# A graph layer with residual and layer norm: seven products for piece 7 of the first pair

### What is the reference?

```python
# x (4096, 256), adj (4096, 4096), t (1,), weight (256, 256), all float32
def reference(x, adj, t, weight):
    ts = t[0]
    support = x @ weight
    gnn = (1.0 - ts) * support + ts * (adj @ support)
    return _layernorm(x + gnn, axis=-1)      # eps 1e-5, no scale and no shift
```

### What was edited?

Piece 7 of the first pair joins the pieces with seven products; the first pair then has four of them and not three. The x forms of piece 7 are made in the first pair in either kernel, since the second, third and fourth pairs use them.

```diff
 FORMED = (3, 5, 7, 9, 11, 13)
-SEVEN = ((9, 11, 13), FORMED, FORMED, (3, 5, 7, 9, 11))
+SEVEN = ((7, 9, 11, 13), FORMED, FORMED, (3, 5, 7, 9, 11))
```

The order of instructions that follows from it on VectorE, in steps 6 and 7 of the first pair:

```diff
   x_forms(7)
+  form_sums(0, 7)          # L395, L398, L401
   low(0, 6)                # L420
   x_low(7), f_low(7)
   low(0, 7)                # L420
+      low part of the sums # L425
   x_low(8)
   x_forms(9), form_sums(0, 9), low(0, 8)
```

### What does the profiler show before the change?

One profiled execution on the slowest core, in us unless ns is written; L12 is line 12 of the kernel. 1 busy time (PEld: TensorE's weight loads), 2 busy tenths in 40 slices (PEclk: granted clock), 3 DMA queues, 4 the chain that ended last, 5 costly groups with the idle time before them and its releaser, 6 DMA issues.

```text
span 375.9 us, 4240 instructions
## 1 busy us (share of the span) xinstructions
PE 365.5 (97%) x1698; PEld 303.6 (81%) x1698; DVE 317.2 (84%) x354; ACT 201.7 (54%) x187; POOL 0.2 (0%) x4
## 2 busy tenths in 40 slices
PE   8999999999999999999999999999999999999991
PEld 4878888788898888888898888888889888887990
DVE  4978799999989988858999998985998998959274
ACT  4776567742636786544524587555162578634012
POOL 0000000000000000000000000000000000000000
PEclk9999999999999999999999999999999999999997
DMA  7999865668363785586535577659326468580002
GB/s 215 399 414 375 330 228 194 208 247 303 136 253 139 268 316 175 213 312 228 223 122 191 221 291 295 220 187 377 144 98 235 157 264 335 224 304 31 2 0 112
DMA packets 18867, 84.42 MB, mean 225 GB/s; under 512 B 2208, under 2 KB 2720, under 8 KB 10656
## 3 DMA queue, kind: packets, MB, share of 16 engines
q1 hardware_dynamic: 17696, 79.70, 57.8%
q10 hardware_dynamic: 1152, 4.46, 3.1%
HBM read 79.95 MB, written 4.19 MB: 224 GB/s over the span
## 4 chain that ended last, share of the span: by engine, by line
PE 89%; DVE 4%; DMA 3%; SPq 2%; ACT 1%; issue 0%; ACTq 0%; DVEq 0%
PE banks L642 83%; PE banks L712 5%; DMA adj_raw<-adj_cols 3%; PE banks L747 2%; SPq L222 2%; DVE adj_lo L420 1%; DVE z L462 1%; ACT adj_hi L271 1%; SPq L208 1%; ACT rows_x L319 0%; DVE rows_x L623 0%; DVE stats L515 0%; DVE adj_sum L471 0%; DVE adj_sum L466 0%; DVE adj_sum L476 0%
## 5 line engine op out<-in xcount | busy, mean ns | idle before, releaser
L420 DVE TENSOR_TENSOR adj_lo<-adj_raw,adj_hi 128x2048 fp32r<-128x2048 f32 x61 | 138.9, 2286 | 20.2 <-ACT adj_hi L271 15.3
L642 PE MATMUL banks<-adj_hi,x_hi 128*128 128x512 f32 (+1 forms) x400 | 153.9, 385 | 1.2 <-DVE adj_lo L420 1.0
L642 PE MATMUL banks<-adj_lo,x_hi 128*128 128x512 f32 (+1 forms) x400 | 153.1, 383 | 0.0
L642 PE MATMUL banks<-adj_hi,x_lo 128*128 128x512 f32 (+1 forms) x400 | 153.1, 383 | 0.0
L271 ACT ACTIVATE adj_hi<-adj_raw 128x2048 fp32r<-128x2048 f32 x41 | 78.2, 1914 | 47.5 <-PE banks L642 22.2
L642 PEld LDWEIGHTS banks<-adj_hi,x_hi 128*128 128x128 f32 x400 | 75.2, 188 | 17.1 <-issue 1.7
L642 PEld LDWEIGHTS banks<-adj_hi,x_lo 128*128 128x128 f32 x400 | 75.2, 188 | 14.7
L642 PEld LDWEIGHTS banks<-adj_lo,x_hi 128*128 128x128 f32 x400 | 75.2, 188 | 14.5
L273 ACT ACTIVATE adj_hi<-adj_raw 128x1024 fp32r<-128x1024 f32 x20 | 21.2, 1060 | 33.0 <-PE banks L642 31.7
L279 ACT ACTIVATE adj_hi<-adj_sum 128x1536 fp32r<-128x1536 f32 x20 | 29.8, 1489 | 15.7 <-PE banks L642 15.7
L425 DVE TENSOR_TENSOR adj_lo<-adj_sum,adj_hi 128x1536 fp32r<-128x1536 f32 x20 | 35.0, 1752 | 1.7 <-ACT adj_hi L279 1.7
(11 more groups left out here) (67 smaller groups left out, 276.5 us busy)
## 6 DMA issues: line engine op xcount, KB each, us to landing
adj_raw<-adj_cols SPq DMA_DIRECT2D x61, 1024.0 KB, 4.9
rows_x<-x_rows SPq DMA_DIRECT2D x31, 256.0 KB, 6.2
z<-x_cols SPq DMA_DIRECT2D x16, 256.0 KB, 5.2
adj_raw<-adj_cols SPq DMA_DIRECT2D x12, 256.0 KB, 6.7
out<-rows_x ACTq DMA_DIRECT2D x3, 1024.0 KB, 4.1
out<-rows_x ACTq DMA_DIRECT2D x1, 512.0 KB, 2.6
out<-rows_x ACTq DMA_DIRECT2D x2, 256.0 KB, 2.0
rows_x<-x_rows ACTq DMA_DIRECT2D x2, 128.0 KB, 4.7
```

The source lines that it names most:

```text
L420: nc.vector.tensor_tensor(adj_lo[:, s, :, :], adj_raw[:, n % RAW, :, :], adj_hi[:, s, :, :].bitcast(F32), ALU.subtract).then_inc(lo_made, 1)
L642: mm = nc.tensor.matmul(ps, wp, ap[:, s, b, cols], start=(first and i == 0), stop=(last and i == 2))
```

### How fast was the old version?

| | |
|---|---|
| time, median of 3 | 377.88 us |
| profiled execution: its time, its span | 377.67 us, 375.9 us |
| TensorE matmul busy | 365.5 us, 97% of the span |
| VectorE busy | 317.2 us, 84% |
| ScalarE busy | 201.7 us, 54% |
| mean granted TensorE clock | 0.995 of full speed |
| the chain that ended last, by engine | PE 89%, DVE 4%, DMA 3%, SPq 2%, ACT 1% |

### Did it help?

Run time went up by 0.76%.

| | before | after |
|---|---|---|
| time, median (7 runs each) | 377.88 us (377.38 to 379.48) | 380.77 us (380.51 to 381.75) |
| ratio | | 1.0076, 95% interval 1.0060 to 1.0092 |
| profiled execution: time, span | 377.67, 375.9 us | 381.75, 380.0 us |
| TensorE matmul busy | 97% | 96% |
| VectorE busy | 317.2 us | 321.0 us |

The kernel is slower by 2.9 us in the medians and by 4.1 us between the two profiled executions. The profiled execution of the changed kernel was the slowest of its seven (381.75 us; the other six took 380.51 to 381.11 us), that of the kernel before took 377.67 us, 0.2 us less than its median.

The account below looks back on a forecast made before the run. TensorE was taken to bound 23.49 to 71.36 us, VectorE also at piece 12. Piece 7's landing 35.14 + 2.59 + 7.52 + 1.67 put piece 9's first sum at 46.92, 4.12 us later: 377.88 + 4.1 = 382.0 us, range 380.7 to 383.0.

Parts of the forecast that it names:

- There is no slack at piece 12: At the start of piece 12: VectorE writes its low part until 71.31 us, just as TensorE has done piece 11.
- VectorE's added work: On VectorE in the first pair: three sums of piece 7, 2.59 us, and the low part of the sums, 1.67 us.
- Where the work stands: Sums ahead of piece 6's low part: VectorE idles until piece 7 lands (35.14 us), then has no gap to piece 12.
- TensorE's saved 0.68 us: One product of three matmuls less on TensorE; the 0.68 us turns into waiting at pieces 6, 8, 10 and 12.
- Behind piece 12 the delay stays: After piece 12: TensorE has the same work as before, so the 4.1 us delay lasts to the end.
- The sum, 4.1 us: First sum of piece 9 starts at 46.92 for 42.80 us; TensorE at piece 12 is late by the same 4.1 us.
- The way to the other side: VectorE's idle time before 42.80 us and the four-slot ring swallow all extra work: 377.2 us; no chance of its own given.

### Why was the prediction right, and which term was too large?

**The main cause.** TensorE cannot start a piece (256 columns of adj) before VectorE has written its low part, the operand minus its rounded high part. The change adds four VectorE operations in a stretch of the first pair where VectorE, and not TensorE alone, sets the pace, and puts three of them, the sums of the blocks of piece 7, behind a load that has not landed, ahead of the low part of piece 6. With these operations alone, TensorE's work left as it was, the kernel took 380.72 us; the changed kernel took 380.77 and 380.67 us in its two series, the kernel before 377.88 and 378.07 us.

**There is no slack at piece 12.** The prediction read from the timeline that VectorE has the low part of piece 12 ready at 71.31 us, just as TensorE has done piece 11. Right: in the trace after the change TensorE waits there and starts at 75.56 us for 71.47. In a second trace of the kernel before it already waited 0.47 us there for VectorE.

**VectorE's added work.** The three sums were put at 2.59 us and the low part of the sums at 1.67. Measured 35.30 to 37.89, 2.59 us, and 43.56 to the next operation at 45.23, 1.67 us. By the Trainium skill, "VectorE: DVE Perf Modes", the section on the TRN2 errata, a float32 tensor_tensor add takes (N + 151)/0.96 ns; taken over to these adds and subtractions, that is an estimate of 1,224 ns for 1,024 columns, 691 for 512 and 1,757 for 1,536, and the trace agrees (1,220, 691 and 1,751 ns).

**Where the work stands.** The prediction said that VectorE would sit idle until piece 7 lands, and that the idle time it had further on would all be used up. Right: it sat idle for 2.95 us, and from there to piece 12 it had no gap. With the sums moved behind the low part of piece 6, the same work took 378.79 us, 1.9 us less than the 380.67 us of the changed kernel in the same comparison.

**TensorE's saved 0.68 us.** It was said to turn into waiting at pieces 6, 8, 10 and 12. Right: TensorE stands idle before those four, 0.24, 1.11, 1.64 and 1.04 us (in a second trace, where piece 7 landed 1.0 us earlier, before the last three: 0.59, 1.64 and 1.06 us).

**Behind piece 12 the delay stays.** Right: from the start of piece 12 to the end of the span there are 304.4 us in every one of the seven traces of this case, whichever kernel it was.

**The sum, 4.1 us.** This is the term that was too large: 4.09 us between the two traces first taken, but 2.9 us between the medians (380.77 and 377.88, where 382.0 was forecast; the time fell inside the range). The prediction took the landings of one execution as those of all. After the change piece 12 starts 40.26 us behind the landing of piece 7; before, 28.67 us behind that of piece 9. So, as long as VectorE is last at piece 12 in either kernel, as it was in these traces, the delay is 40.26 - 28.67 = 11.59 us, plus the landing of piece 7, less that of piece 9. With 35.30 and 42.80 us it is 4.09, with 34.30 and 43.52, from a second trace of each kernel, 2.37. The medians lie between. The landings of piece 7 ranged from 33.9 to 35.3 us in the seven traces, and the latest was that of the first trace of the changed kernel. Its other six runs have spans of 378.7 to 379.3 us; less 304.4 and 40.26 us that puts the landing at 34.0 to 34.6 us, an estimate.

**The way to the other side.** The prediction held that VectorE's idle time could not swallow the work, and that at least 1.35 us of the 4.26 would be left (379.2 us). Right for the changed order. With the sums behind the low part of piece 6 more of it is swallowed: 378.79 us, 0.7 us above the 378.07 us of the kernel before beside it. That bound was too high: it filled the idle brackets of one trace. Piece 12 starts at 72.49 us with the better order, 1.02 us behind the one trace of the kernel before and 0.29 behind the other (72.20), since the landings differ. The brackets also leave out the overlap that comes back with each idle stretch that goes: the low part of piece 8 is 2.28 us long in the first trace, from 45.39 us, and the next operation starts 2.20 us behind its start, so three stretches make about 0.24 us, an estimate.

**What stays open.** With the 21 matmuls, the slots and ScalarE's passes of the change, but VectorE's added work left out, the kernel took 377.54 us, 0.53 us less than the kernel before, where its trace shows piece 12 starting at 71.60 us, no earlier than the 71.47 before. That TensorE, and not VectorE, is last at piece 12 in other executions would explain it, and so would an earlier landing of piece 9 on average; neither was traced.

### What carries over to other kernels?

When a cheaper form for one engine is paid for by another, look at the stretch where it would stand, not at the shares over the span: VectorE is busy 84% of the whole kernel, but without a gap from 42.80 us to piece 12. Put preparation for the next piece behind the work that the current piece needs, above all if it waits for a load; here that order alone was worth 1.9 us of the 2.6 us that the change cost beside it (380.67 for 378.07 us). And where the chain begins at a landing, take that landing from more than one execution before a tenth of a microsecond is argued over.

### What did the runs show of the hardware?

Loads of 1 MB issued while all DMA engines were busy (their busy share reads 1.00 in one trace and 1.01 in the other from 27 to 35 us) did not land at fixed times. In the changed kernel piece 7, issued at 27.3 us in both traces, landed at 35.30 us in one execution and at 34.30 us in the next, and that microsecond came back whole at the end: spans of 380.0 and 379.0 us. VectorE's and TensorE's own durations repeated to 0.01 us over the same stretch (40.26 us from the landing of piece 7 to the start of piece 12 in three traces of two kernels).

TensorE's busy share fell from 97% to 96%, which is the size of the loss (4.1 us of 380 in these traces) but does not tell where it arose; the waits do, 5.4 us for VectorE where there had been 1.0. The Trainium skill, "Perfetto Trace Analysis", the section on identifying the most-contended engine, says that matmul busy share is no good measure of how close a kernel is to the roofline, the most that the chip could do, because matmuls are pipelined. The traces agree on the pipelining: a matmul is shown 0.39 us long where the next one starts 0.23 us behind it, so each wait cost 0.16 us more than the idle time shown. The granted clock read 1.00 from 40.0 to 75.5 us before the change and after it, waits included, which is the level of 2.4 GHz; none of the loss came from the clock.
